# A four-layer graph network on one core: the adjacency build goes from 625 steps to 416 tiles

## The chip, the cores and the metric

The kernel runs on one core of one Trainium2 chip. The metric is the device time of one execution in microseconds (us). A core has five engines that run their own instruction queues and meet at semaphores: TensorE (PE, with its weight loads listed apart as PEld), VectorE (DVE), ScalarE (ACT), GpSimd (POOL) and SyncE (SP).

## The reference

There are 3125 nodes with 128 features and 53125 edges, sorted by their target node `dst`. The network has four layers, each followed by a sum with its input and a layer norm:

```
x = layernorm(x + gin(x))      # four times: relu((x + sum of x[src] over edges into a node) @ W1 + b1) @ W2 + b2
x = layernorm(x + rgcn(x))     # per edge type a mean of x[src] @ W[type], 8 types
x = layernorm(x + attention(x))# per edge a weight, 16 types from 8 bases
x = layernorm(x + gated(x))    # per edge x[src] @ W[type] + bias, gated, 8 types
```

The first of them takes the same sum over edges four times. The kernel therefore builds the adjacency matrix once (entry: the number of edges from a source to a target), adds the identity, and then does each sum as a dense product. The change is in this build.

## The kernel before

The edges stand in 416 tiles of 128, one edge a partition. The matrix `adj` lies in SBUF as bf16, source numbers by their low seven bits on the partitions and by their high bits `h` (25 values) along the row, targets along the row as well.

**Setup** (VectorE lines 1924 to 2026). Targets are cut into fine blocks of 16 nodes (`FB`), 196 of them; two fine blocks are a pair, 98 of them (`PAIRS`). Since a tile can reach over the border of a block, the kernel walks 625 steps (`FSTEPS`), each of which is one tile against one block; the step list (which tile, which block) is worked out from the tiles' last targets by comparisons (`fcmp_m`, `fsel_m`) and by sums on TensorE. From it come, for each step, the key `fkey` of every edge in its block (-1 for an edge of another block), the low source number `flow`, the place of the block among six half banks of PSUM, and, for each group, the number of the pair that must have been cleared. Places and pair numbers are integers in one row of the tile `temp` (`fslot_i`), 32 words for each loop turn.

**Build** (VectorE 2035 to 2044, TensorE 1199 to 1212, ScalarE 1710 to 1730). VectorE makes one-hots in groups of five steps (`FG`), in five buffers (`FNB`): `flo` says which of 128 low source numbers an edge has (one instruction for a group), `foh` which of 400 columns, 25 high source numbers by 16 targets (one instruction a step). TensorE adds `flo` transposed times `foh` into the PSUM place of the block: one matmul of 400 columns a step. Before each turn of 25 steps it loads 30 registers from `temp` (line 1202, places and pair numbers), then in each group waits for the one-hots (`foh_ready`) and for the pair's clearing (`zeroed`). Two blocks, a pair, fill a slot of PSUM; there are three slots. When a pair's last step is through (`fstep_done`, against a number in `ends_i`), ScalarE copies the slot into `adj` (line 1712) and clears it (1716). VectorE adds the identity when nearly all pairs are out (2059), and for the last columns after the last pair (2064).

**Behind the build** come the four dense layers (TensorE 1319 and 1255), and then three passes over the edges, in which GpSimd gathers rows by indirect DMA (line 1001). In the first of these passes TensorE sums tiles too: line 1506 loads the places of four or five tiles, two for a tile, from the tile `temp` again, where they lie in a row of 34 words a turn (`walk1`, 17 tiles a turn, at tiles 0, 4, 8 and 12 of it). So the loads have 8, 8, 8 and 10 registers, and each is followed by as many matmuls (line 1517). The first six turns of that pass and the last are written out, those between are a loop.

Order is kept by hand: each engine's instructions stand in the order of the code, and semaphores are counted. `link` makes VectorE wait for its own last instruction.

Of the kernel before, what the change touches and what calls it, by code (L numbers as in the profile page):

```python
# [79 lines left out]
FG, FNB = 5, 5  # L80
FIT = -(-(TILES + FBLOCKS - 1) // (FG * FNB))
FSTEPS = FIT * FG * FNB
FH = -(-FSTEPS // 2)
FW = 2 * FH
AHEAD = FG * FNB
FROW = 32
# [18 lines left out]
assert max(FSTEPS, TILES, PAIRS) <= COUNT_MASK  # L105
# [49 lines left out]
def gnn(nc, x, src, dst, ea1, ea2, et16, et8, g0w1, g0b1, g0w2, g0b2, g1w, g1root, g1bias,  # L155
        g2w, g2comp, g2aw1, g2ab1, g2aw2, g2ab2, g2upd, g3w, g3bias, g3gw, g3gb, g3loop, out):
    with ExitStack() as ctx:
# [142 lines left out]
        fcmp_m = carve([TQ, TC, FW], BF16)  # L300
        fsel_m = carve([TQ, TC, FW], BF16)
        step_io = carve([P, FW])
        IW = FW + P + TC + 1 + FCOLS
# [9 lines left out]
        bs_f, ts_f = (late_columns(BLOCKS - 3)[:, k * WSTEPS:(k + 1) * WSTEPS] for k in range(2))  # L313
        edge_i = carve([1, 2, WSTEPS + SPT], I32)
# [6 lines left out]
        fbs_f = carve([P, FW])  # L321
        fts_f = carve([P, FW])
        fclamp = carve([P, FW])
        fcount = carve([P, FW])
        pair_i = carve([P, 2, FW], I32)
        pair_f = carve([P, FW])
        slot_i = carve([1, 2, FW], I32)
        slot_f = carve([1, 2, FW])
        assert used[0] <= (BLOCKS - 3) * NA // 2 + LATE and 2 * FB * TURN <= 2 * LATE
# [25 lines left out]
        o1 = FNB * FG * FCOLS // 2  # L355
        o2 = o1 + FNB * FG * P // 2
        o3 = o2 + FCOLS // 2
        foh = feat[:, 0:o1].bitcast(BF16).rearrange("p (g j k) -> p g j k", g=FNB, j=FG)
        flo = feat[:, o1:o2].bitcast(BF16).rearrange("p (g n j) -> p g n j", g=FNB, j=FG)
        col_io = feat[:, o2:o3].bitcast(I16)  # L360
        fkey = feat[:, o3:o3 + FW]
        check_out = feat[0:1, o3 + FW:o3 + FW + CHECKW + 3]
# [4 lines left out]
        assert o3 + FW + CHECKW + 3 <= NP + PARTS3 * NP // 2  # L367

        temp = sb("temp", [P, max(3 * KB, 5 * FW // 2)])
# [3 lines left out]
        fslot_i = temp[0:1, 0:FIT * FROW].bitcast(I32).rearrange("p (i w) -> p i w", i=FIT)  # L373
# [3 lines left out]
        flow = temp[:, 2 * FW:2 * FW + FW // 2].bitcast(BF16)  # L377
# [18 lines left out]
        ends_f = sb("ends_f", [P, 1])  # L396
        node_io = sb("node_io", [P, P])
        node_rep = sb("node_rep", [P, P * FG // 2])
        node_iof = node_rep[:, :].bitcast(BF16).rearrange("p (n j) -> p n j", j=FG)
# [467 lines left out]
        def _(pool):  # L867
            o = 0
            for w, pat, cm in ((FW, [[1, FW]], 0), (P, [[1, P]], 0), (TC, [[1, TC]], TC),
                               (1, [[1, 1]], 1), (FCOLS, [[1, FCOLS]], 0)):  # L870
                nc.gpsimd.iota(iota_i[:, o:o + w], pattern=pat, base=0, channel_multiplier=cm).then_inc(iota_set, 1)
                o += w
# [232 lines left out]
        def _(pe):  # L1105
# [3 lines left out]
            def halves(b):  # L1109
                return [acc[:, (b + h) * KB:(b + h) * KB + FH] for h in range(2)]  # L1110

            pe.wait_ge(sel_ready, 1)
            for h in range(2):
                for c in range(TC):
                    last = nc.tensor.matmul(halves(5)[h], ones_b[:, :],
                                            fcmp_m[:, c, h * FH:(h + 1) * FH], start=(c == 0), stop=(c == TC - 1))
            last.then_inc(walk_ps, 1)
            pe.wait_ge(sel_ready, 2)
# [24 lines left out]
            for n, (bank, numbers) in enumerate(((3, (FINE,)), (1, (FINE, REL, HIGH)), (5, (LOW,)))):  # L1143
                if n == 0:
                    pe.wait_ge(sel_ready, 4)
                    pe.wait_ge(hT_ready, 2)
                for h in range(2):
                    last = selected(halves(bank)[h], numbers, lambda c: fsel_m[:, c, h * FH:(h + 1) * FH])
            last.then_inc(walk_ps, 1)
            pe.wait_ge(sel_ready, 5)  # L1150
            selected(acc[:, 0:STEPS], (FINE, REL), lambda c: sel_m[:, c, :]).then_inc(walk_ps, 1)

            pe.wait_ge(idents_set, len(SCALES))
# [20 lines left out]
            nc.tensor.transpose(acc[0:1, 5 * KB + 384:5 * KB + 384 + P], ends_f[:, :], ident[:, :])  # L1174
# [15 lines left out]
            for b in (1, 2, 3, 4, 5, 0):  # L1190
                if b == 5:
                    pe.wait_ge(ends_set, 2)
                elif b == 0:
                    pe.wait_ge(late_counted, LATE_READ)
                    pe.wait_ge(walk_set, 4)
# [3 lines left out]
            with pe.Fori(0, FIT) as k:  # L1199


                _, vals = nc.values_load_multi_w_load_instructions(
                    fslot_i[0:1, bass.ds(k, 1), 0:AHEAD + FNB].rearrange("p i w -> p (i w)"), engines=[mybir.EngineType.PE],
                    min_val=0, max_val=(2 * FSLOTS - 1) * KB,
                    skip_runtime_bounds_check_because="a fine block number mod 6, times 512; a pair number plus 1")
                places, turns_ = vals[0:AHEAD], vals[AHEAD:]
# [708 lines left out]
        def _(dve):  # L1915
# [91 lines left out]
            def fine_steps(bank):  # L2007
                return acc[:, bank * KB:(bank + 2) * KB].rearrange("p (h s) -> p h s", h=2)[:, :, 0:FH]

# [695 lines left out]
```

## Time and profile before

| | us |
|---|---|
| median of 3 runs (2305.95 to 2307.18) | 2306.28 |
| profiled execution | 2306.99 |
| its span, first to last instruction | 2305.0 |
| TensorE busy (matmuls) | 1468.4 |
| VectorE busy | 974.8 |
| ScalarE busy | 634.7 |
| GpSimd busy | 1361.8 |

The span is one profiled execution; the busy times are sums over it and overlap. In the whole span's chain of waits GpSimd's gathers hold 48% and TensorE 23%, but these belong to the passes; the build lies in the first 270 us and has its own limits. The granted clock of TensorE over the span was 0.799 of full speed.

### The profile page before, as it was taken

Reading aid. Unit: us, or ns where it says so; the run is one execution under the profiler, and the core shown is the slowest. Engines: PE = TensorE matmul, PEld = TensorE weight load, DVE = VectorE, ACT = ScalarE, POOL = GpSimd, SP = SyncE. Lnnn points to the kernel's source line nnn. Section 1 sums busy time; section 2 is a strip of 40 time slices with the busy share of each in tenths; the row PEclk is TensorE's granted clock in tenths of the full one; section 3 lists DMA queues with packets and bytes.
Section 4 is the critical chain, followed back from the end, with each engine's and each line's share of the span. In section 5 each row is a group of like instructions: output and inputs, shape, how many; then the busy total and the mean of one; then the engine's idle time right before and its main releaser. Section 6 shows DMA issues by size and latency. Waiting matters only on the chain.

```text
span 2305.0 us, 32103 instructions
## 1 busy us (share of the span) xinstructions
PE 1468.4 (64%) x7460; PEld 1016.8 (44%) x7585; DVE 974.8 (42%) x2411; ACT 634.7 (28%) x1678; POOL 1361.8 (59%) x1567
## 2 busy tenths in 40 slices
PE   4666699999997777777777355555545433334333
PEld 3333355454555666665665343333333333233232
DVE  9999723131386444444444643333333322222122
ACT  2777400000002333333333444444444000000000
POOL 4000026770003777777777777777777777777775
PEclk8888899999998898899888777667676665656666
DMA  1000001110113333333333222222222222222221
GB/s 30 0 0 0 15 12 10 12 8 1 19 40 107 93 108 96 112 110 93 112 111 119 58 80 80 70 79 79 74 75 80 68 56 56 56 56 56 55 56 46
DMA packets 126220, 137.50 MB, mean 60 GB/s; under 512 B 80273, under 2 KB 97433, under 8 KB 123000
## 3 DMA queue, kind: packets, MB, share of 16 engines
q0 software_dynamic: 40896, 81.94, 13.6%
q1 hardware_dynamic: 85240, 54.54, 7.8%
q8 instruction: 40, 0.66, 0.1%
q14 instruction: 44, 0.36, 0.1%
HBM read 91.88 MB, written 44.52 MB: 59 GB/s over the span
## 4 chain that ended last, share of the span: by engine, by line
POOL 48%; PE 23%; issue 19%; DVE 5%; ACT 3%; DMA 1%; POOLq 1%; DVEq 0%; ACTq 0%
POOL adj L1001 48%; PE acc L1319 17%; PE acc L1211 3%; ACT adj L1712 1%; DVE feat L2042 1%; ACT acc L1716 1%; PE misc L1255 1%; PE acc L1487 0%; PE acc L1590 0%; DVE adj L2633 0%; DMA adj<-table,adj 0%; PE acc L1517 0%; DVE adj L2632 0%; POOLq L997 0%; PE acc L1255 0%
## 5 line engine op out<-in xcount | busy, mean ns | idle before, releaser
L1001 POOL DMA_INDIRECT adj<-table,adj x832 | 795.2, 956 | 253.5 <-issue 252.6
L1590 PE MATMUL acc<-adj 128*128 x1760 | 358.2, 380 | 517.5 <-DMA adj<-table,adj 261.6
L1590 PEld LDWEIGHTS acc<-adj 128*128 128x128 f32 x1760 | 322.0, 280 | 568.7 <-issue 568.6
L1001 POOL DMA_INDIRECT adj<-tablex,adj x416 | 392.9, 944 | 210.8 <-issue 126.4
L1788 ACT ACTIVATE adj<-adj 128x128 f32<-128x128 f32 x832 | 264.1, 389 | 551.6 <-DMA adj<-tablex,adj 282.5
L1319 PE MATMUL acc<-adj,feat 128*128 (+2 forms) x2031 | 401.5, 353 | 10.6 <-issue 6.9
L1517 PE MATMUL acc<-adj 128*128 128x128 f32 x1664 | 251.6, 316 | 116.5 <-ACT adj L1788 104.8
L2030 DVE TENSOR_TENSOR adj<-acc,drel 128x768 f32<-128x768 f32 (+1 forms) x148 | 139.8, 947 | 428.7 <-PE acc L1590 428.4
L1517 PEld LDWEIGHTS acc<-adj 128*128 128x128 f32 x1664 | 237.3, 226 | 155.4 <-issue 155.3
L1319 PEld LDWEIGHTS acc<-adj,feat 128*128 (+1 forms) x2100 | 186.1, 98 | 215.0 <-issue 10.9
L947 POOL TENSOR_TENSOR node_rep<-node_rep,compb 128x128 f32<-128x128 f32 x128 | 58.9, 461 | 324.1 <-DMA node_rep<-in_L_gnn_weight_dram 315.3
L1487 PE MATMUL acc<-adj 128*128 128x512 f32 (+2 forms) x400 | 187.2, 609 | 34.7 <-ACT adj L1803 34.7
L1211 PE MATMUL acc<-feat 128*128 128x400 bf16 x625 | 142.4, 388 | 78.8 <-ACT acc L1716 60.8
L2380 DVE TENSOR_TENSOR adj<-misc,adj 128x512 f32<-128x512 f32 x196 | 130.2, 715 | 68.4 <-PE acc L1517 66.7
L2042 DVE TENSOR_SCALAR feat<-feat 128x400 bf16<-128x400 int16 x625 | 155.8, 313 | 0.0
L1211 PEld LDWEIGHTS acc<-feat 128*128 128x128 bf16 x625 | 78.4, 126 | 143.4 <-issue 126.9
L1765 ACT ACTIVATE adj<-feat 128x4 int32 (+1 forms) x98 | 17.5, 203 | 403.2 <-PE acc L1590 403.2
L1487 PEld LDWEIGHTS acc<-adj 128*128 128x128 f32 x400 | 76.9, 231 | 91.1 <-issue 48.9
L1749 ACT ACTIVATE feat<-acc,l0c 128x512 f32<-128x512 f32 (+1 forms) x28 | 15.6, 634 | 342.7 <-PE acc L1319 276.6
L1712 ACT ACTIVATE adj<-acc 128x800 f32 (+1 forms) x98 | 81.1, 827 | 55.4 <-PE acc L1211 55.1
L2454 DVE TENSOR_TENSOR adj<-acc,adj 128x128 f32<-128x128 f32 x50 | 14.6, 291 | 189.6 <-PE acc L1590 96.0
L1716 ACT ACTIVATE acc<-zerob 128x800 f32<-128x800 bf16 x98 | 82.5, 842 | 9.8 <-ACT adj L1712 1.5
(352 smaller groups left out, 1214.3 us busy)
## 6 DMA issues: line engine op xcount, KB each, us to landing
table<-adj SPq DMA_DIRECT2D x24, 1024.0 KB, 4.3
adj<-table,adj POOLq DMA_INDIRECT x834, 2.5
table<-adj SPq DMA_DIRECT2D x25, 512.0 KB, 2.9
adj<-tablex,adj POOLq DMA_INDIRECT x416, 2.5
table<-adj SPq DMA_DIRECT2D x25, 64.0 KB, 2.0
out_dram<-adj SPq DMA_DIRECT2D x24, 64.0 KB, 1.5
temp<-in_x_dram SPq DMA_DIRECT2D x4, 256.0 KB, 3.2
wrel<-node_rep SPq DMA_DIRECT2D x16, 64.0 KB
```

Source lines behind the costliest of these rows:

```text
L1001: pool.indirect_dma_start(ring[:, p_, 0:D], None, rows_, bass.IndirectOffsetOnAxis(ap=gidx[:, p_:p_ + 1], axis=0)).then_inc(msgs_in[third_ ...
L1211: nc.tensor.matmul(acc[:, bass.ds(places[q * FG + j], FCOLS)], flo[:, q, :, j], foh[:, q, j, :], start=False, stop=True, skip_group_check= ...
L1319: last = nc.tensor.matmul(acc[:, c * KB:c * KB + chunk(c)], x3[:, s, bass.ds(b, 1), :].rearrange("p b f -> p (b f)"), adj[:, bass.ds(b, 1) ...
L1487: nc.tensor.matmul(o, xT1[:, b.r, :], table, start=True, stop=True).then_inc(prod_full[j], 1)
L1517: last = nc.tensor.matmul(acc[:, bass.ds(blk[2 * j + w], P)], ring[:, place_of(1, t, c) + j, 0:D], hot1[:, hot_slot(t, k), z, w * P:(w + 1 ...
L1590: last = nc.tensor.matmul(acc[:, bass.ds(blk[s], width)], hot[:, c, j, :], ring_flat[:, bass.ds(place[s], width)], start=False, stop=True, ...
L1712: nc.scalar.activation(adj[:, :, bass.ds(i * (TURN * 2 * FB) + r * 2 * FB, 2 * FB)].rearrange("p h (k n) -> p h k n", k=2), fslots[r % FSL ...
L1716: nc.scalar.activation(fslots[r % FSLOTS], zerob[:, 0:FCOLS].unsqueeze(1).to_broadcast([P, 2, FCOLS]), ACT.Copy).then_inc(zeroed, 1)
L1788: last = nc.scalar.activation(o, o, ACT.Copy, scale=WEIGHT[ph][:, bass.ds(tiles_from(u, c) + j, 1)])
L2030: return nc.vector.tensor_tensor(o, numbers.unsqueeze(1).to_broadcast([P, n, P]), drel[:, bass.ds(s, n)].unsqueeze(2).to_broadcast([P, n, ...
L2042: last = nc.vector.tensor_scalar(foh[:, q, j, :], col_io, fkey[:, bass.ds(k * (FG * FNB) + q * FG + j, 1)], None, ALU.is_equal)
L2380: nc.vector.tensor_tensor(hot1[:, hot_slot(t, k), 0:n_, :], kind_ps.unsqueeze(1).to_broadcast([P, n_, WIDE]), key1[:, bass.ds(t.num(TPT, j ...
```

## The change

The 625 steps become 416 tiles. A tile is set against two neighbouring blocks at once: its first edge's block and the one behind it. `foh` is now 800 columns wide (the key of an edge is 400 times its block's distance from the tile's first block, plus its place in the block), so an edge is never left out, and each tile gives two matmuls of 400 columns with the same `flo`, into two places. Groups have four tiles and there are four buffers (`FG, FNB = 4, 4`); 104 groups. A group must not span more than two neighbouring pairs; the check on the input that guards this (`check_out`) gets 104 more numbers and moves ahead of the build.

On TensorE the loop is gone: the 104 groups are written out, and each begins with a load of nine registers: eight places and one pair number. They stand in `temp`, at its start, as 104 rows of nine 32-bit words (`fwalk_i`), one row behind the other. Semaphore values for `foh_ready` are constants.

In the setup the step list falls away with its comparisons and sums. The keys are worked out per edge in the edges' own layout (`key_q`) and turned into place by TensorE; places and pair numbers come from the tiles' first targets (`firsts_i`), on one partition; `ends_i` comes from a comparison of first blocks with pair numbers (`ends_m`), summed by TensorE. On ScalarE the copies of tile numbers go ahead of the copies for the later walk.

```diff
-FG, FNB = 5, 5
-FIT = -(-(TILES + FBLOCKS - 1) // (FG * FNB))
+FG, FNB = 4, 4
+FIT = TILES // (FG * FNB)
+FROW, LOADED = 2 * FG + 1, 1
...
-        fslot_i = temp[0:1, 0:FIT * FROW].bitcast(I32).rearrange("p (i w) -> p i w", i=FIT)
+        fwalk_i = temp[0:1, 0:t2].bitcast(I32).rearrange("p (i w) -> p i w", i=FIT * FNB // LOADED)
...
-            with pe.Fori(0, FIT) as k:
-                _, vals = nc.values_load_multi_w_load_instructions(
-                    fslot_i[0:1, bass.ds(k, 1), 0:AHEAD + FNB].rearrange("p i w -> p (i w)"), engines=[mybir.EngineType.PE],
...
-                for q in range(FNB):
-                    pe.wait_ge(foh_ready, k * FNB + (q + 1))
-                    pe.wait_ge(zeroed, turns_[q] & COUNT_MASK)
-                    for j in range(FG):
-                        nc.tensor.matmul(acc[:, bass.ds(places[q * FG + j], FCOLS)], flo[:, q, :, j], foh[:, q, j, :],
-                                         start=False, stop=True, skip_group_check=True).then_inc(fstep_done, 1)
+            for g in range(FIT * FNB):
+                if g % LOADED == 0:
+                    _, walked = nc.values_load_multi_w_load_instructions(
+                        fwalk_i[0:1, g // LOADED, :], engines=[mybir.EngineType.PE], min_val=0, max_val=(2 * FSLOTS - 1) * KB,
...
+                places = walked[g % LOADED * 2 * FG:(g % LOADED + 1) * 2 * FG]
+                pe.wait_ge(foh_ready, g + 1)
+                pe.wait_ge(zeroed, walked[LOADED * 2 * FG + g % LOADED] & COUNT_MASK)
+                for j in range(FG):
+                    nc.tensor.matmul(acc[:, bass.ds(places[2 * j], FCOLS)], flo[:, g % FNB, :, j], foh[:, g % FNB, j, 0:FCOLS],
+                                     start=False, stop=True, skip_group_check=True)
+                    nc.tensor.matmul(acc[:, bass.ds(places[2 * j + 1], FCOLS)], flo[:, g % FNB, :, j], foh[:, g % FNB, j, FCOLS:2 * FCOLS],
+                                     start=False, stop=True, skip_group_check=True).then_inc(fstep_done, 1)
...
-            for c in range(TC):
-                last = nc.vector.tensor_scalar(fcmp_m[:, c, :], step_io[0:TQ, :], tmax[0:TQ, 5, c:c + 1], None, ALU.is_gt)
-            last.then_inc(sel_ready, 1)
...
+            link(nc.vector.tensor_tensor(key_q[:, :].rearrange("q (c p) -> q c p", c=TC), by_tile, by_tile[:, :, 0:1].to_broadcast([TQ, TC, P]),
+                                         ALU.subtract))
+            for c in range(TC):
+                nc.vector.tensor_scalar(ends_m[:, c, :], node_io[0:TQ, 0:PAIRS], ends_at[:, c:c + 1], None, ALU.is_ge)
+            link(nc.vector.scalar_tensor_tensor(key_q[:, :], key_q[:, :], float(FCOLS // FB), parts[:, REL, :], ALU.mult, ALU.add))
+            link(nc.vector.tensor_tensor(key_q[:, :], key_q[:, :], parts[:, HIGH, :], ALU.add))
...
-            for c in range(TC):
-                last = nc.vector.tensor_scalar(fsel_m[:, c, :], fts_f[0:TQ, :], tile_io[0:TQ, c:c + 1], None, ALU.is_equal)
...
-            link(nc.vector.tensor_tensor(fbs_f[:, :], step_io[:, :], fts_f[:, :], ALU.subtract))
-            link(nc.vector.tensor_scalar(fclamp[:, :], fbs_f[:, :], float(FBLOCKS - 1), None, ALU.min))
-            link(nc.vector.tensor_copy(pair_i[:, 0, :], fclamp[:, :]))
-            link(nc.vector.tensor_single_scalar(pair_i[:, 1, :], pair_i[:, 0, :], 1, ALU.arith_shift_right))
-            link(nc.vector.tensor_copy(pair_f[:, :], pair_i[:, 1, :]))
...
+            dve.wait_ge(ends_in, 48)
+            nc.vector.tensor_scalar(turn_q[0:1, 0, :], firsts_i, float(FB), None, ALU.add)
+            link(nc.vector.tensor_single_scalar(first_i, firsts_i, 4, ALU.arith_shift_right))
+            nc.vector.tensor_single_scalar(turn_q[0:1, 1, :], turn_q[0:1, 0, :], 5, ALU.arith_shift_right)
+            for w in range(2):
+                last = nc.vector.tensor_scalar(fine_f[0:1, :, w], first_i, float(w), None, ALU.add)
+            link(last)
...
+            link(nc.vector.tensor_scalar(six_i[0:1, 0, :, :], fine_f[0:1, :, :], 171.0, None, ALU.mult))
+            link(nc.vector.scalar_tensor_tensor(turn_w[0:1, :], in_groups[:, :, 0], 1.0, in_groups[:, :, FG - 1], ALU.add, ALU.min))
+            link(nc.vector.tensor_single_scalar(six_i[0:1, 1, :, :], six_i[0:1, 0, :, :], 10, ALU.arith_shift_right))
+            nc.vector.tensor_scalar(fturn_i, turn_w[0:1, :].rearrange("p (i q) -> p i q", q=LOADED), 1.0, None, ALU.add)
...
+            link(nc.vector.scalar_tensor_tensor(slot_f[0:1, :, :], six_i[0:1, 1, :, :], -2.0 * FSLOTS, fine_f[0:1, :, :], ALU.mult, ALU.add))
+            link(nc.vector.tensor_scalar(fplace_i, slot_f[0:1, :, :].rearrange("p (i t) w -> p i (t w)", i=FIT * FNB // LOADED),
+                                         float(KB), None, ALU.mult))
...
+            by_tiles(flow, 2).then_inc(walk_set, 1)
+            by_tiles(fkey, 1).then_inc(walk_set, 1)
...
-            link(nc.vector.scalar_tensor_tensor(by_halves(fkey), by_halves(fbs_f), -float(FB), fine_steps(1), ALU.mult, ALU.add))
-            nc.vector.engine_nop().then_inc(walk_set, 1)
-            link(nc.vector.scalar_tensor_tensor(fkey[:, :], fkey[:, :], 1.0, fcount[:, :], ALU.add, ALU.mult))
-            link(nc.vector.tensor_scalar(fkey[:, :], fkey[:, :], -1.0, None, ALU.add))
```

## Rows read from the trace of the kernel before

**Rows 1.** The page's span; the chain of waits over the build, share by line.

```profile
span 2305.0 us, 32103 instructions
...
by line: PE acc L1211 31.6%; issue 20.4%; ACT adj L1712 13.7%; DVE feat L2042 13.5%; ACT acc L1716 11.9%; DVE feat L2038 2.4%; DVEq L2042 2.1%; DVE adj L2059 1.1%; ACTq L1712 0.6%; ACTq L574 0.5%; ACTq L573 0.5%; DVEq L2038 0.5%; DVEq L2035
```

**Rows 2.** Window over the build: length, busy us of each engine, granted clock.

```profile
43.40:267.00 223.60, 143.89 (x629) 78.69 (x627) 210.00 (x759) 159.11 (x195) 0.00 (x0) 0.87 0.00 0
```

**Rows 3.** Lines of the build: ns min/median/max, first and last start; waits; ScalarE.

```profile
L1211 PE MATMUL acc<-feat x625: 332/333/541, 46.3 to 265.8; 128*128 128x400 bf16 x157
...
DVE feat L2038 <- PE acc L1211: 13.5, 17, 1.2
...
L1712 ACT ACTIVATE adj<-acc x98: 818/820/838, 47.6 to 266.2; 128x800 f32 x84, 128x800 bf16<-128x800 f32 x14
L1716 ACT ACTIVATE acc<-zerob x98: 841/842/842, 48.6 to 267.1; 128x800 f32<-128x800 bf16 x98
```

**Rows 4.** VectorE's timeline, one group: start, us, instruction.

```profile
46.67 0.54 DVE L2038 TENSOR_TENSOR feat<-node_rep,temp 128x640 bf16<-128x640 bf16 x1
47.13 1.24 DVE L2042 TENSOR_SCALAR feat<-feat 128x400 bf16<-128x400 int16 x5
48.30 0.54 DVE L2038 TENSOR_TENSOR feat<-node_rep,temp 128x640 bf16<-128x640 bf16 x1
```

**Rows 5.** TensorE's timeline, a group and the first behind a loop turn.

```profile
160.88 1.04 PE L1211 MATMUL acc<-feat 128*128 128x400 bf16 x5 [0.65 <-ACT acc L1716]
164.59 1.73 PE L1211 MATMUL acc<-feat 128*128 128x400 bf16 x5 [2.68 <-ACT acc L1716]
```

**Rows 6.** The loop's register load and branch, as in rows 3.

```profile
L1202 PEldq TENSOR_LOAD <-temp x25: 2357/2359/2566, 43.4 to 259.0; - x25
...
L1199 PEldq COMPARE_BRANCH  x25: 83/215/244, 52.5 to 265.4; - x25
```

**Rows 7.** Matmuls of the build in one stretch at the lower clock.

```profile
L1211 PE MATMUL acc<-feat x5: 541/541/541, 147.9 to 149.2; 128*128 128x400 bf16 x5
```

**Rows 8.** Register loads of the first pass, in four short windows.

```profile
L1506 PEldq TENSOR_LOAD <-temp x2: 603/603/603, 735.6 to 737.3; - x2
...
L1506 PEldq TENSOR_LOAD <-temp x1: 1082/1082/1082, 742.0 to 742.0; - x1
...
L1506 PEldq TENSOR_LOAD <-temp x2: 1945/1946/1946, 746.3 to 750.7; - x2
...
L1506 PEldq TENSOR_LOAD <-temp x1: 2434/2434/2434, 763.3 to 763.3; - x1
```

**Rows 9.** Address instructions of the matmuls behind the first of those loads.

```profile
L1517 PEldq FUSED_REGOPS  x8: 37/37/42, 736.4 to 737.2; - x8
```

**Rows 10.** VectorE's timeline over the setup: where the removed stretches begin and end.

```profile
9.03 1.91 DVE L1952 TENSOR_SCALAR adj<-adj,tmax 104x626 bf16<-104x626 f32 x4
...
18.04 0.80 DVE L1967 COPY adj<-acc 128x626 f32<-128x626 f32 x1
...
20.80 0.61 DVE L1973 COPY adj<-acc 128x450 f32<-128x450 f32 x1
...
23.42 0.81 DVE L1978 TENSOR_TENSOR adj<-adj 128x626 f32<-128x626 f32 x1
...
27.67 0.95 DVE L1988 TENSOR_SCALAR adj<-adj 1x900 int32<-1x900 int32 x1
28.55 1.24 DVE L1989 TENSOR_SCALAR adj<-adj 1x626 int32<-1x626 f32 x1
...
35.09 0.60 DVE L1998 CAST adj<-adj 104x512 f32<-104x512 int32 x1
...
38.42 0.80 DVE L2014 CAST temp<-acc 128x626 bf16<-128x626 f32 x1
...
42.06 0.61 DVE L2022 SCALAR_TENSOR_TENSOR drel<-adj,acc 128x440 bf16<-128x440 f32 x1
```

**Rows 11.** VectorE's timeline at the build's end.

```profile
264.55 3.34 DVE L2059 TENSOR_TENSOR adj<-adj,ident 128x3072 bf16<-128x3072 bf16 x1
```

More of the change, by code:

```diff
@@ L104 @@
 CHECKW = 25 + 24 + TILES
-assert max(FSTEPS, TILES, PAIRS) <= COUNT_MASK
+assert max(TILES, PAIRS) <= COUNT_MASK and FSTEPS == TILES
+assert all(f * 171 >> 10 == f // (2 * FSLOTS) for f in range(FBLOCKS + 1))
 assert TQ * TC == TILES and WIDE == 2 * FB * R1 and TURNS == BLOCKS and (BLOCKS - 1) * P < NA <= NP
@@ L320, in gnn @@
         firsts_f, lasts_f = carve([1, TILES]), carve([1, TILES])
[L321 to L329, printed above, removed]
+        first_i = carve([1, TILES], I32)
+        turn_q = carve([1, 2, TILES], I32)
+        turn_w = carve([1, TILES // FG])
+        fine_f = carve([1, TILES, 2])
+        six_i = carve([1, 2, TILES, 2], I32)
+        slot_f = carve([1, TILES, 2])
+        assert used[0] <= (BLOCKS - 4) * NA // 2 + LATE and 2 * FB * TURN <= 2 * LATE
         feat = sb("feat", [P, NP + PARTS3 * NP // 2])
@@ L376, in gnn @@
         assert 3 * TILES <= 3 * KB
-        flow = temp[:, 2 * FW:2 * FW + FW // 2].bitcast(BF16)
+        flow = temp[:, t2:t3].bitcast(BF16)
         l0c = sb("l0c", [P, 2 * D + 2 * LAYERS])
@@ L1107, in _ @@
             pe.sem_inc(xTb_ready, 2)
-            def halves(b):
-                return [acc[:, (b + h) * KB:(b + h) * KB + FH] for h in range(2)]
             pe.wait_ge(sel_ready, 1)
-            for h in range(2):
-                for c in range(TC):
[L1115 to L1118, printed above, removed]
             for c in range(TC):
@@ L1141, in selected @@
                 return last
[L1143 to L1148, printed above, removed]
+            pe.wait_ge(sel_ready, 2)
+            for c in range(TC):
+                nc.tensor.transpose(acc[:, KB + c * TQ:KB + (c + 1) * TQ], key_q[:, c * P:(c + 1) * P], ident[0:TQ, 0:TQ])
+            for c in range(TC):
+                nc.tensor.matmul(acc[0:1, 5 * KB + 384:5 * KB + 384 + PAIRS], ones_b[:, 0:1], ends_m[:, c, :], start=(c == 0), stop=(c == TC - 1))
+            pe.wait_ge(idents_set, len(SCALES))
+            for c in range(TC):
+                last = nc.tensor.matmul(acc[:, 2 * KB + c * TQ:2 * KB + (c + 1) * TQ], parts[:, LOW, c * P:(c + 1) * P], idents[4][:, :],
+                                        start=True, stop=True)
             last.then_inc(walk_ps, 1)
-            pe.wait_ge(sel_ready, 5)
+            pe.wait_ge(sel_ready, 3)
             selected(acc[:, 0:STEPS], (FINE, REL), lambda c: sel_m[:, c, :]).then_inc(walk_ps, 1)
-            pe.wait_ge(idents_set, len(SCALES))
             for n, kind in enumerate((KIND8, KIND16)):
@@ L1700, in _ @@
                                      misc[:, 0:TILES].rearrange("p (c q) -> p c q", c=TC), ACT.Copy).then_inc(tiles_set, 1)
+            act.wait_ge(places_set, 2)
+            for k, by in enumerate((3, RING)):
+                nc.scalar.activation(turn_f[0:1, k, :], turn_i[0:1, k, :], ACT.Copy, scale=-float(by)).then_inc(places_set, 1)
             act.wait_ge(late_counted, LATE_SUMS)
@@ L1933, in _ @@
             o = 0
[L1934 removed]
+            for t, w in ((step_io, WSTEPS), (node_io, P), (tile_io, TC), (part_io, 1), (col_io, 2 * FCOLS)):
                 link(nc.vector.tensor_copy(t[:, :], iota_i[:, o:o + w]))
```

121 lines of the change are left out of this document (51 added, 70 removed).

## The prediction

> **What bounds the kernel now.** I first took the page's span and the chain of waits cut to the adjacency build, then a window over the build, then the single lines of TensorE, VectorE and ScalarE in it. The chain of the build is mixed: 31.6% TensorE's matmuls (L1211), 20.4% issue, 13.7% and 11.9% ScalarE's copies out and clears, 13.5% VectorE's one-hots (L2042) [rows 1]. In the window VectorE is busy 210.0 of 223.6 us, TensorE 143.9, ScalarE 159.1, at a granted clock of 0.87 [rows 2]. So VectorE sets the pace, and it waits for TensorE 17 times, 13.5 us in all; ScalarE needs 0.83 + 0.84 = 1.67 us for each of 98 pairs, 164 us, and is no bound. The 625 matmuls start between 46.3 and 265.8 us [rows 3], so the build's body takes 219.5 us.
>
> VectorE's pace: one group of five steps goes from 46.67 to 48.30, 1.63 us: 0.46 for the table of low numbers and 5 x 0.234 for the block one-hots [rows 4]. 125 x 1.63 = 204, plus the 13.5 of waits, is the 219.5.
>
> TensorE's part of the waits is its loop turn. Inside a turn five matmuls go through in 1.04 us; at the turn it stands still for 2.68 us, and the row blames a ScalarE clear that was done long before [rows 5]. What fills the gap is the load of 30 registers, 2.36 us, and a branch of 0.22 [rows 6]. VectorE runs five groups ahead, so most of it is covered.
>
> **The change part by part.**
>
> *VectorE's one-hots.* 104 groups instead of 125, of four tiles. The block one-hot has 800 columns instead of 400. From rows 4 it costs at least 0.234 (no growth) and at most 0.468 (all of it doubles); the table of low numbers at most its 0.46. A group is then 4 x 0.234 + 0.37 = 1.31 to 4 x 0.468 + 0.46 = 2.33 us. I take the middle, 1.8; whether this counts depends on TensorE.
>
> *TensorE's matmuls.* 832 instead of 625, of the same 400 columns. In a burst five take 1.04 us, the last 0.33 of it [rows 5], so they follow each other at 0.17 to 0.18; a group of eight needs 1.4 us of the array. At the lower clock level (1.2 GHz) the same matmul lasts 0.54 instead of 0.33 and five starts lie 0.33 apart [rows 7]: 2.7 us a group.
>
> *TensorE's issue, the term that decides.* Each group now has its own load of nine registers, and it stands in TensorE's queue between the last matmul of one group and the first of the next: behind it wait eight matmuls, and for those VectorE (for a free buffer) and ScalarE (for a finished pair). What does such a load cost? The 30-register load costs 2.36, 0.079 a register [rows 6]. But the first pass has loads of eight and ten registers by single tile counts (L1506), out of the same tile `temp`, at 34 words a turn. In its first turn, whose rows start at multiples of 32 bytes, eight registers cost 0.603 and ten 1.08. In its second turn all rows lie 136 bytes on, 8 bytes past a multiple of 16, and the very same loads cost 1.946 and 2.434 [rows 8]: 0.243 a register. The pair 0.603 and 1.08 says how it comes together: eight go in fours, and two left over cost (1.08 - 0.603) / 2 = 0.24 each. So a load whose start is a multiple of 16 bytes goes four registers at a time, and any other goes one at a time at 0.243. The old rows were 32 words apart, always the first kind. The new rows are nine words, 36 bytes, apart: only every fourth starts at a multiple of 16. That makes 26 loads of 0.603 + 0.24 = 0.84 and 78 of 9 x 0.243 = 2.19 us, together 193 us against 25 x 2.36 = 59.
>
> The Trainium skill (Runtime: NRT & Kernel Launch, Instruction fetch mechanics) gives about 200 ns a register, "even for bulk", speaking of loads from HBM. The 30-register row, at 79 ns a register, is against it; the second turn's 243 is near it. By it each load would be an estimated 1.8 us, and the time 2380.
>
> What else the queue does in a group: the first pass, which is written out in its first turns with eight matmuls by those registers behind a load, shows it. Loads start at 735.6 and 737.3, 1.7 us apart with 0.60 of load [rows 8], and the address instructions of its eight matmuls run from 736.4 to 737.2, 0.115 apart [rows 9]. So 1.1 us a group stands beside the load. Bounds: 0.92 (eight times 0.115 alone) and 1.25 (one more instruction of 0.115 for the second wait). A group of TensorE's queue is then 0.84 + 1.1 = 1.94 or 2.19 + 1.1 = 3.29 us, in the mean 2.95. That is over VectorE's top (2.33), over ScalarE's pair (1.67 for some 1.06 groups) and over the array even at its lower clock (2.7): the queue becomes the bound, and nothing hides it. The branch that goes (25 x about 0.3 us) is inside this count, as the cycle was taken from written-out code.
>
> *The setup.* VectorE loses the work by 625 steps: 1.91 (L1952), 18.04 to 20.80 (2.76), 23.42 to 27.67 (4.25), 28.55 to 35.09 (6.54), 38.42 to 42.06 (3.64), together 19.1 us [rows 10]. It gains, by the nearest rows there: eight operations on 104 x 512 or less, about 3.3 us (0.80 for 626 columns); on one partition five of 416, four of 832 and three of 104 numbers, 7.2 us (0.95 for 900); two copies out of PSUM, 1.8; one more maximum and a wider column table, 1.0. Sum 13.3; net -5.8. Bounds: -9, and 0 if the one-partition work runs beside GpSimd's as L1989 did (1.24 for 626). The sums over the old step lists on TensorE go too, but VectorE set that stretch. Three moved waits cost nothing: the list of first nodes and GpSimd's checks, for which VectorE now waits ahead of the build, are ready early in the setup, and ScalarE's copies for GpSimd's walk, now behind the tile numbers, have the first twelve pairs of the build as cover. The first load (0.84, an aligned row) also ends before the first one-hots are ready, where now 2.36 ends after them: another -1.0. First matmul at 46.3 - 6.8 = 39.5.
>
> *The end.* VectorE's identity add over most of the matrix, 264.55 to 267.89, ends after the last matmul today [rows 11]; with groups 3 us apart it is done before: -0.7. The layers and passes behind the build start later and are otherwise as before; GpSimd's slices of weights also start at the build's end, ahead of its gathers, and shift with it.
>
> **Sum.** After the first group 103 more: 78 x 3.29 + 25 x 1.94 = 305.1. The last matmul starts 1.2 us into its group: 39.5 + 305.1 + 1.2 = 345.8, against 265.8: +80.0, and -0.7 at the end: +79.3. The profiled execution took 2306.99 us (span 2305.0 and 2 us around it [rows 1]); 2306.99 + 79.3 = 2386.3. That execution lies 0.7 above the median, 2306.28, so I say 2386. The issue term alone moves this by 104 x (-0.18 to +0.15) = -19 to +16, the setup by -3 to +6.
>
> **The rivals.**
>
> *Faster: the load costs by its count alone.* Then all 104 cost 0.84, if the two turns of rows 8 differ by something else, as DMA traffic that the build does not have. A group takes 1.94: 103 x 1.94 = 199.8, the last matmul starts at 240.5, -25.3 - 0.7: 2280. It is decided at a load of about 1.09 us, where the two kernels are equal. For it: the 30-register loads are cheap in this very stretch. Against it: 603 and 1946 repeat to a nanosecond or two in rows of the same instruction. If VectorE's one-hots then really doubled (2.33 a group) it would be 2321 instead. The Trainium skill speaks for this rival too: the same page and section says that taken branches are expensive and written-out code is preferred; the row prices such a turn at 0.2 to 0.3 us [rows 6].
>
> *Only rows 8 bytes off are slow.* The trace shows no start 4 or 12 bytes past a multiple of 16. If those 52 were as fast as aligned ones: 26 x 3.29 + 77 x 1.94 = 234.9, which ends at 275.6: +9.8 - 0.7: 2315. An odd word is no better placed than an even one, so this is unlikely.
>
> *Cheap loads, but the array at its lower clock throughout.* 832 x 0.333 = 277 us, ending at 317: +51 - 0.7: 2357. Now the lower clock follows the 2.7 us gaps; with cheap loads there would be none so long.
>
> **How the numbers follow.** Forecast 0.82; faster rival 0.10; half of the rows 0.04; lower clock 0.02; some mixture that lands within 0.2% (4.6 us, about what a measurement of this kernel tells from no change) 0.02. The likeliest gives 2386; its own range, from the issue and setup bounds, is 2364 to 2408. With the lower-clock case taken in, 2356 to 2408 holds about 8 in 10. Slower 0.88, same 0.02, faster 0.10.
>
> **What would show it.** Right: in the build, TensorE's loads stand in two sorts, 26 near 0.84 and 78 near 2.19 us, and the distance of groups follows a period of four; VectorE idles about 40% of the build, waiting for L1211's successor; the first matmul starts near 39.5 us and the last near 346. Wrong: all loads under 1 us (rival one), or VectorE busy throughout the build. The setup step is wrong if the first matmul starts after 43 us.

## The result and the profile after

The changed kernel takes 2391.1 us in the median of 8 runs (2389.98 to 2395.63), the kernel before 2305.2 (2302.46 to 2307.18): a ratio of 1.0377, 95% interval 1.0365 to 1.0388, slower. The profiled execution took 2391.04 us, with a span of 2389.3. Against the execution profiled before, whose span was 2305.0, it is 84.3 us longer, and that divides so:

| stretch, us | before | after | difference | predicted |
|---|---|---|---|---|
| span's start to the build's first matmul | 46.34 | 42.82 | -3.5 | -6.8 |
| first to last matmul of the build | 219.43 | 309.16 | +89.7 | +86.8 |
| last matmul of the build to first of the layers | 7.24 | 7.67 | +0.4 | -0.7 |
| from there to the span's end | 2031.99 | 2029.65 | -2.3 | 0 |

First the build as a whole, in the window and in the waits of the changed kernel (columns as in [rows 2] and [rows 3]; the waits: us in total, times, longest):

```profile
42.80:351.90 309.10, 163.93 (x831) 94.91 (x832) 185.82 (x522) 161.68 (x193) 0.00 (x0) 0.98 0.00 1
```

```profile
PEld acc L1203 <- issue: 189.1, 111, 2.5
ACT adj L1706 <- PE acc L1205: 141.3, 97, 7.7
DVE feat L2026 <- PE acc L1205: 117.2, 97, 1.6
PE acc L1203 <- ACT acc L1710: 96.8, 56, 1.9
```

VectorE, which was busy 210.0 of 223.6 us and waited 13.5 [rows 2, 3], now waits 117.2 us for TensorE, and ScalarE 141.3. TensorE's weight loads wait 189.1 us for "issue", that is for nothing the profile shows as work. The fourth row blames ScalarE's clears (L1710) for 96.8 us of the matmuls' idle time, which lies beside the weight loads' and does not add to it. At 37 of these 56 places the clear had ended before the load did, at 17 at most 0.13 us after it, so there the name is only the last semaphore that the profile sees. At the other two it ended 0.76 us after the load.

Where it was, the register loads say (ns min/median/max, first and last start). The first row is all of the build's, the second is a window with two of them:

```profile
L1196 PEldq TENSOR_LOAD <-temp x104: 840/2166/2187, 39.7 to 348.4; - x104
...
L1196 PEldq TENSOR_LOAD <-temp x2: 842/1504/2166, 110.4 to 113.7; - x2
```

All 104 loads fetch nine registers. 26 of them take about 0.85 us (the first 1.05) and 78 about 2.17; together 191.4 us. In TensorE's timeline the two sorts show as gaps (in brackets: idle time before the instruction, and who is named as its end):

```profile
100.19 0.36 PE L1203 MATMUL acc<-feat 128*128 128x400 bf16 x1 [1.73 <-ACT acc L1710]
102.79 0.36 PE L1203 MATMUL acc<-feat 128*128 128x400 bf16 x1 [1.06 <-ACT acc L1710]
106.20 0.36 PE L1203 MATMUL acc<-feat 128*128 128x400 bf16 x1 [1.86 <-ACT acc L1710]
...
114.79 0.36 PE L1203 MATMUL acc<-feat 128*128 128x400 bf16 x1 [0.41 <-issue]
```

102.79 and 114.79 stand behind loads of 0.85, the other two behind loads of 2.17. At 100.19 the load had ended at 99.95 and the clear that is named at 99.39: the load decided. 114.79 shows what a short load leaves, 0.41 us. At 102.79 the name is true: the load was done at 101.90, the clear at 102.66. This place and 305.16 are the two. Four neighbouring groups make one period: one short, three long (the distances of their starts are 1.95 and three times about 3.28 us in the median).

### The profile page after: what moved, and what is told of

Same layout as the page of the kernel before. It is cut to its first block, busy times and chain, and to the rows that moved or that the text cites. A ratio compares the mean times of both kernels' runs of the same rounds, so it can differ in the third digit from the quotient of the medians.

```text
span 2389.3 us, 32020 instructions
## 1 busy us (share of the span) xinstructions
PE 1493.8 (63%) x7630; PEld 1034.8 (43%) x7755; DVE 949.6 (40%) x2174; ACT 638.6 (27%) x1678; POOL 1357.6 (57%) x1567
## 4 chain that ended last, share of the span: by engine, by line
POOL 46%; PE 24%; issue 19%; ACT 5%; DVE 3%; DMA 1%; POOLq 1%; ACTq 0%; DVEq 0%
POOL adj L1003 46%; PE acc L1313 17%; PE acc L1203 3%; PE acc L1205 2%; ACT adj L1706 2%; ACT acc L1710 2%; PE misc L1249 1%; DMA adj<-tablex,adj 1%; PE acc L1584 1%; DMA adj<-table,adj 0%; DVE adj L2620 0%; ACT adj L1782 0%; DVE adj L2619 0%; PE acc L1249 0%; POOLq L999 0%
## 5 line engine op out<-in xcount | busy, mean ns | idle before, releaser
L1203 PE MATMUL acc<-feat 128*128 128x400 bf16 x416 | 143.3, 344 | 147.2 <-ACT acc L1710 96.8
L2030 DVE TENSOR_SCALAR feat<-temp,feat 128x800 bf16<-128x800 int16 x416 | 149.1, 420 | 0.0
L1205 PE MATMUL acc<-feat 128*128 128x400 bf16 x416 | 140.9, 339 | 0.0
L1203 PEld LDWEIGHTS acc<-feat 128*128 128x128 bf16 x416 | 47.5, 114 | 200.7 <-issue 189.1
L1706 ACT ACTIVATE adj<-acc 128x800 f32 (+1 forms) x98 | 82.0, 837 | 141.3 <-PE acc L1205 141.3
L1481 PEld LDWEIGHTS acc<-adj 128*128 128x128 f32 x400 | 78.2, 234 | 91.6 <-issue 49.3
```

Source lines behind the costliest of these rows:

```text
L1203: nc.tensor.matmul(acc[:, bass.ds(places[2 * j], FCOLS)], flo[:, g % FNB, :, j], foh[:, g % FNB, j, 0:FCOLS], start=False, stop=True, skip ...
L1205: nc.tensor.matmul(acc[:, bass.ds(places[2 * j + 1], FCOLS)], flo[:, g % FNB, :, j], foh[:, g % FNB, j, FCOLS:2 * FCOLS], start=False, sto ...
L1481: nc.tensor.matmul(o, xT1[:, b.r, :], table, start=True, stop=True).then_inc(prod_full[j], 1)
L1706: nc.scalar.activation(adj[:, :, bass.ds(i * (TURN * 2 * FB) + r * 2 * FB, 2 * FB)].rearrange("p h (k n) -> p h k n", k=2), fslots[r % FSL ...
L2030: last = nc.vector.tensor_scalar(foh[:, q, j, :], col_io, fkey[:, bass.ds(k * AHEAD + q * FG + j, 1)], None, ALU.is_equal)
```

## The experiments

In all of them "theory one" is the prediction's: a load that starts at a multiple of 16 bytes fetches four registers at a time, every other load one at a time.

### Rows of eight words: every load on a multiple of 16 bytes

The block numbers get a table of their own, eight words a group, and the pair numbers another, of which one load fetches four for four groups.

```
-        fwalk_i = temp[0:1, 0:t2]...(i=FIT * FNB // LOADED)
+        AT, EACH, OF_PLACES = 0, 1, 2 * TILES
+        fplaces = temp[0:1, AT:AT + OF_PLACES].bitcast(I32)
+        fturns = temp[0:1, AT + OF_PLACES:AT + OF_PLACES + FIT * FNB].bitcast(I32)
...
+                if g % FNB == 0:
+                    _, turns_ = ...load(fturns[0:1, g:g + FNB])
+                if g % EACH == 0:
+                    _, walked = ...load(fplaces[0:1, g * 2 * FG:(g + EACH) * 2 * FG])
```

> The changed kernel with its places in rows of eight words, 32 bytes apart, from the start of the tile, so that every group's load starts at a multiple of 16 bytes; the pair numbers follow behind and are loaded four at a time, every fourth group. Theory one (a load that starts at a multiple of 16 bytes goes four registers at a time, any other one at a time): 104 loads of eight near 0.60 us and 26 of four near 0.32; a group of TensorE's queue takes 0.60 + (0.32 + 0.06) / 4 + 1.14 = 1.83 us (1.14 is what stood beside the load in the changed kernel's trace), 103 of them 188.5, so the last matmul starts near 232 instead of 352 us and the time is about 2272, under the kernel before. Rival (the address has no part in it, 26 loads are short for another reason, as what else runs beside them): most loads stay at 0.243 us a register, 1.95, and the time stays within some 25 us of 2391.

Measured: 2284.6 us (2283.9 to 2285.7), ratio to the kernel before 0.9911, interval 0.9895 to 0.9928. It was run again beside later kernels:

> The version with rows of eight again, beside the next two: 2284 to 2286.

Measured: 2287.5 us (2283.4 to 2289.1), ratio 0.9910 (0.9897 to 0.9924). So the same kernel, with the same work in every other engine, is about 105 us faster than the changed one and about 20 faster than the one before. Its loads:

```profile
L1202 PEldq TENSOR_LOAD <-temp x104: 585/590/600, 40.3 to 242.6; - x104
...
L1198 PEldq TENSOR_LOAD <-temp x26: 330/334/520, 39.7 to 236.9; - x26
```

Together 70.2 us instead of 191.4. The build's body takes 202.8 us. The forecast was some 12 us too low. Of the 103 distances between groups, 16 are over 2.3 us, 2.58 in the mean, against 1.84 for the others: 16 x 0.74 = 11.9 us. One of them, in TensorE's timeline and in ScalarE's:

```profile
113.36 0.35 PE L1209 MATMUL acc<-feat 128*128 128x400 bf16 x1 [0.55 <-ACT acc L1716]
117.64 0.36 PE L1209 MATMUL acc<-feat 128*128 128x400 bf16 x1 [1.06 <-ACT acc L1716]
```

```profile
115.74 0.84 ACT L1712 ACTIVATE adj<-acc 128x800 f32 x1 [0.98 <-PE acc L1211]
116.67 0.84 ACT L1716 ACTIVATE acc<-zerob 128x800 f32<-128x800 bf16 x1
```

The group before 117.64 started at 115.04. Its first matmuls end a pair, which ScalarE has waited for; it copies the pair out from 115.74 and clears its slot until 117.51, and only then the next group may begin. Here the releaser's name is true: matmul, copy, clear, matmul in a row, 2.60 us, though the load costs 0.59. The changed kernel has the same 2.60 us from 100.19 to 102.79; elsewhere its loads hid it.

### The same tables, four bytes on

```
-        AT, EACH, OF_PLACES = 0, 1, 2 * TILES
+        AT, EACH, OF_PLACES = 1, 1, 2 * TILES
```

> As rows32, but all rows lie one word further on, so that no load starts at a multiple of 16 bytes (all start 4 bytes past one). Theory one: 104 loads near 8 x 0.243 = 1.95 us and 26 near 0.97, a group 1.95 + 1.03 / 4 + 1.14 = 3.34, the last matmul near 388 us, the time about 2427, slower than the changed kernel. Rival: as rows32.

Measured, in a single run: 2426.1 us, 141 more than at offset 0 for four bytes of address. The loads:

```profile
L1202 PEldq TENSOR_LOAD <-temp x104: 1927/1933/1952, 41.0 to 382.3; - x104
...
L1198 PEldq TENSOR_LOAD <-temp x26: 996/999/1197, 39.7 to 372.1; - x26
```

Eight registers cost 1.93 (0.242 each) instead of 0.59, four 1.00 instead of 0.33. Theory one holds: a group takes 3.31 us in the mean, where 3.34 was forecast, and the total fits to a microsecond. The rival by which only rows 8 bytes off are slow is out: these are 4 bytes off. 158 matmuls of this build ran at the lower level of TensorE's clock (granted 0.90), and it cost nothing: behind groups with five or more of them the next one starts 3.04 us later, behind groups without one 3.05. The queue is the bound here, and the array has time to spare.

### The kernel before, its table four bytes on

```
-        fslot_i = temp[0:1, 0:FIT * FROW]
+        fslot_i = temp[0:1, 1:1 + FIT * FROW]
```

> The kernel before with its rows of places and pair numbers one word further on in the tile: the loop, the 625 steps and the 30 registers a turn stay. Theory one: each load goes from 2.36 to 30 x 0.243 = 7.3 us; a turn of TensorE's queue is then at least 7.3 + 25 x 0.115 + 1.5 = 11.7 us instead of 8.8, so 25 turns are 290 us instead of 220, and the time is about 2375. Rival (the old loads were short because there were many registers in each): no change, 2306.

Measured, in a single run: 2441.8 us. The 30-register load of [rows 6] goes from 2.36 to this:

```profile
L1202 PEldq TENSOR_LOAD <-temp x25: 7066/7071/7270, 43.5 to 386.9; - x25
```

That is 0.236 a register. The old kernel was fast because its rows start at multiples of 16 bytes, not because it loads 30 at once. The rise, 136 us, is twice what was expected. The first matmul comes 4.7 us later. The gap in front of the first matmul of a turn grew from 3.01 to 7.72 us (median distance of starts), all of the extra 4.71, 24 times, 113 us, of which the other gaps gave back 9. VectorE's lead of five groups covered nothing of the load's rise. The matmuls' own distances grew by another 26 us: 317 instead of 157 took over 0.45 us, at a granted clock of 0.73 in the build instead of 0.88. How much of these 26 us a steady clock would have saved is not shown.

### Loads of 12 and 11 registers

```
-                        fplaces[0:1, g * 2 * FG:(g + EACH) * 2 * FG]
+                        fplaces[0:1, g * 2 * FG:min((g + EACH) * 2 * FG + 4 - g % 2, OF_PLACES)]
```

Rows of eight words, from which an even group loads 12 and an odd one 11; the surplus is not used.

> As rows32, but with each row three or four words of the next are loaded as well and not used: 12 registers for even groups, 11 for odd ones. Theory one (fours, and what is left over one at a time): 12 cost three fours, 0.80 to 0.85 us, and 11 cost two fours and three single ones, 0.60 + 0.73 = 1.33: the longer load is the cheaper. In the mean 0.49 more than rows32, 104 x 0.49 = 51 us: about 2323. Rivals: a cost by the number of registers alone would give 12 more than 11; a cost that rises when a load crosses a 32-byte border would make both slow, 2.7 and more.

Measured, in a single run: 2327.6 us. Two neighbouring loads, the second of 12 registers:

```profile
L1202 PEldq TENSOR_LOAD <-temp x1: 1322/1322/1322, 100.2 to 100.2; - x1
...
L1202 PEldq TENSOR_LOAD <-temp x1: 845/845/845, 102.7 to 102.7; - x1
```

The 12-register loads take 0.85 us, the 11-register ones 1.32: one register fewer costs 0.47 more. Fours at 0.26 each, and a rest of three at 0.24 each (0.59 + 3 x 0.243 = 1.32). So the price goes by start and by rest, and not by the count. That the total fits the forecast 2323 is partly luck: over the rows of eight the loads grew by 50.5 us, as expected, but the build's body by 41 only, and the forecast for the rows of eight had been 12 too low.

### One load for four groups, written out and as a loop

`EACH = 4`: 32 block numbers in one load, 26 times; then the same with a loop of 26 turns around four groups.

```
-        AT, EACH, OF_PLACES = 0, 1, 2 * TILES
+        AT, EACH, OF_PLACES = 0, 4, 2 * TILES
...
-            for g in range(FIT * FNB):
+            with pe.Fori(0, FIT) as k:
```

> As rows32, but the places of four groups in one load of 32 registers, 26 of these. Theory one: eight fours, 2.17 us, so with the pair numbers (2.17 + 0.32 + 0.12) / 4 + 1.08 = 1.73 us a group against VectorE's 1.69: both are about equally late, the last matmul starts near 223 us, the time is about 2261 to 2264. If instead a load's cost went by registers alone at what rows32 shows for eight, it would be the same as rows32.

> As rows32_four, but TensorE's part is a loop of 26 turns of four groups instead of being written out. If the branch costs what the trace of before shows (0.2 to 0.3 us, with its address work some 0.5 a turn), it is 26 x 0.5 = 13 us later than rows32_four if nothing covers it, and less where VectorE is the later one: 2262 to 2276. If writing out was worth more than that (code that has to be fetched again behind each branch), over 2280.

Measured: 2327.8 us written out (ratio 1.0098, 1.0081 to 1.0115) and 2351.6 as a loop (1.0204, 1.0187 to 1.0221). The first misses by 65 us, and it is 43 slower than one load a group, with less load in all: 26 loads of 2.13 and 26 of about 0.33, 64.2 us against 70.2. The timeline and the windows of the written-out one show both reasons (windows: columns as in [rows 2]):

```profile
120.77 0.36 PE L1209 MATMUL acc<-feat 128*128 128x400 bf16 x1 [2.19 <-DVE feat L2036]
...
122.12 0.54 PE L1211 MATMUL acc<-feat 128*128 128x400 bf16 x1
122.45 0.54 PE L1209 MATMUL acc<-feat 128*128 128x400 bf16 x1
...
127.42 0.36 PE L1209 MATMUL acc<-feat 128*128 128x400 bf16 x1 [0.47 <-ACT acc L1716]
...
131.02 0.36 PE L1209 MATMUL acc<-feat 128*128 128x400 bf16 x1 [2.06 <-ACT acc L1716]
```

```profile
120.70:124.40 3.70, 3.63 (x12) 1.83 (x13) 0.93 (x3) 0.84 (x1) 0.00 (x0) 0.56 0.00 0
124.40:128.90 4.50, 3.97 (x21) 2.18 (x19) 4.26 (x13) 4.05 (x5) 0.00 (x0) 0.98 0.00 0
```

After standing for 2.2 us TensorE runs ten matmuls at the lower level of its clock, 0.33 us apart instead of 0.17 (granted 0.56 in this stretch), and then at the upper. It does not happen behind every load: of the 20 gaps of 2.39 to 2.54 us between starts behind a load, 15 were followed by it, and none of the five shorter ones (1.79 to 2.09). Over the build 157 matmuls last over 0.45 us, 24.5 us in all; with one load a group there were 8, 1.3 us. Here this is time lost: the stretches from load to load with such matmuls last 10.13 us in the mean, those without 8.47. That is 23 of the 43 us. The other 20 are gaps: 78.2 us beyond the matmul pace against 58.2, of which 25 stand behind a load (2.40 between starts in the median, 54 us in all) and the rest before groups like 127.42, where TensorE has come so close to ScalarE's three slots that it waits there, and then stops for the load again. My 2261 to 2264 had counted the load against averages, as if four groups of buffers would level it out.

The loop adds 23.8 us for 26 turns, 0.92 a turn where at most 0.5 was expected. The distance of starts across a turn grows from 2.40 to 3.12, 18 of the 24 us. The Trainium skill (Runtime: NRT & Kernel Launch, Instruction fetch mechanics) says that a taken branch whose target lies outside the pages at hand has to wait for a fetch, and that kernels prefer full unrolling where possible. The written-out kernel is the faster of these two; that such a fetch is in the 0.92 us is not shown by any row. For the change it decided nothing, as its loads grew by 132 us, over five times as much.

### One load for two groups

`EACH = 2`, loads of 16 registers.

> The version with rows of eight, but one load of 16 registers for each two groups (1.12 us each by the fours, 52 of them, instead of 104 of 0.59), and the four pair numbers for each four groups as there. Sum of loads as before within 3 us. Theory A (the 43 us that one load for four groups lost came from the length of the single stall: after 2.4 us without a matmul the granted clock falls and 12 matmuls go at 0.33 us, and the ring of four buffers does not cover it): a stall of 1.2 to 1.5 us stays at full clock, as the stalls of 1.32 us did in the version with 12 and 11 registers, so fewer than 20 matmuls at 0.54 us, body 198 to 208 us, time 2280 to 2290. Rival B (fewer and larger loads lose by their number, a third of the way for each doubling): 2300 to 2308.

Measured: 2289.95 us (2289.5 to 2293.5), ratio 0.9928 (0.9913 to 0.9944). 52 loads of 1.10 us, no matmul over 0.45 us, granted clock 1.00, body 205.3 us. Theory A holds for the total and the clock, rival B is out: from one group to two the body grew by 3 us, from two to four by 41. With gaps of up to 1.5 us between starts the clock stayed up. The expectation's "after 2.4 us the clock falls" is too strong, as the 15 of 20 above show.

### GpSimd out of VectorE's way

A wait in GpSimd's queue holds its walk for the later passes back until two one-hot groups of the build are out.

```
             WHOLE = (TURNS - 1) * SPT
+            pool.wait_ge(foh_ready, 2)
```

On the changed kernel:

> The changed kernel, with GpSimd's last part of the walk for the passes held back until two groups of one-hots are ready. It tests why the setup shrank by less than I said: VectorE's first one-hot came at 40.83 us instead of 37.7. Theory A (VectorE's instructions are stretched where GpSimd works beside them): the casts and the compare at 34 to 38 us get shorter (0.6 us for the cast that took 1.35), the first matmul starts 1 to 2 us before 42.8, the time is about 2390. Theory B (the added instructions are simply dearer than the rows I took): the first matmul stays at 42.8.

Measured, in a single run: 2393.2 us, within the changed kernel's own spread. First matmul 40.81 instead of 42.82. The same two casts of VectorE in the changed kernel and in this one:

```profile
34.40 1.08 DVE L1999 TENSOR_SCALAR late<-tile 128x15 f32<-128x15 int32 x2
35.40 1.35 DVE L2001 CAST adj<-adj 104x512 f32<-104x512 int32 x1
```

```profile
34.41 0.21 DVE L2000 TENSOR_SCALAR late<-tile 128x15 f32<-128x15 int32 x2
34.54 0.41 DVE L2002 CAST adj<-adj 104x512 f32<-104x512 int32 x1
```

So GpSimd beside them cost the setup 2.0 us. Whether the kernel is better for it was then tried where VectorE counts more, on the rows of eight:

> Rows of eight, and GpSimd's walk for the later passes waits until two one-hot groups of the build are out, so that it does not run beside VectorE's last steps of the setup. Theory A (those steps are stretched by GpSimd's work beside them; in the look at the nine-register kernel the first matmul came 2.0 us sooner): first matmul near 40.8, 1.5 to 2.5 us less in all, 2282 to 2283. Rival B (GpSimd's delayed work then comes late to somebody behind the build, as the look's 2393.2 beside 2391.1 may say): 2285 to 2288.

Measured: 2292.8 us (2290.4 to 2293.6), 5.3 more than 2287.5 for the rows of eight beside it. The first matmul comes 2.2 us sooner, the last 3.8 later. The timelines of GpSimd and of VectorE:

```profile
42.17 23.90 POOL L926 TENSOR_SCALAR walk_i<-adj 1x72 int32<-1x72 f32 x1 [11.62 <-DVE feat L2037]
...
70.24 1.55 POOL L935 TENSOR_SCALAR walk_i<-adj 1x450 int32<-1x450 f32 x1
```

```profile
64.28 1.42 DVE L2037 TENSOR_SCALAR feat<-temp,feat 128x800 bf16<-128x800 int16 x4
65.75 0.42 DVE L2033 TENSOR_TENSOR feat<-node_rep,temp 128x512 bf16<-128x512 bf16 x1
66.09 3.51 DVE L2037 TENSOR_SCALAR feat<-temp,feat 128x800 bf16<-128x800 int16 x4
...
69.86 2.15 DVE L2037 TENSOR_SCALAR feat<-temp,feat 128x800 bf16<-128x800 int16 x4
```

An operation on 72 numbers, 1.53 us in the rows of eight, takes 23.9 us beside VectorE's one-hots. It ends at 66.07, just behind VectorE's first pause of the build (0.06 us before 65.75). In the changed kernel with the same wait VectorE pauses sooner, 0.27 us before 49.23, and the operation ends at 49.32, after 7.0 us. Once it is through, GpSimd's next ones hold VectorE up: 3.51 us for 1.42 of work. The Trainium skill (SBUF — State Buffer, SBUF: two separate sides) says that GpSimd and VectorE, the latter in a mode with two ports or with two inputs from SBUF, share a port pair as an exclusive lock, held for a whole instruction. The stretched rows fit that in both directions; that the lock is the cause is not shown.

What the build lost came through a third engine. Behind its first twelve pairs ScalarE waits for the end of GpSimd's walk (`act.wait_ge(places_set, 6)`), which now comes at 71.79. ScalarE and TensorE:

```profile
65.70 0.84 ACT L1713 ACTIVATE adj<-acc 128x800 bf16<-128x800 f32 x1 [0.41 <-PE acc L1212]
...
73.06 0.84 ACT L1713 ACTIVATE adj<-acc 128x800 f32 x1 [5.59 <-issue]
```

```profile
74.97 0.52 PE L1210 MATMUL acc<-feat 128*128 128x400 bf16 x1 [5.82 <-ACT acc L1717]
```

ScalarE stands for 5.59 us, until GpSimd is done and its own next load (0.78 us, from 71.98) is through; meanwhile no slot is cleared, and the starts of two matmuls lie 6.15 us apart. VectorE, held up itself, had this group ready at 65.69 and the next at 69.61, and cost nothing. So the build lost what the setup had gained, and more.

> Both: loads of 16 registers for two groups and GpSimd's walk behind the second group. If both theories A hold: 2 us less than the version with loads of 16 alone, 2278 to 2288. If the delayed walk is late for somebody: no less than that.

Measured: 2293.05 us (2287.8 to 2296.4), against 2289.95 without the wait. In the profiled executions the first layer matmul comes 2.05 us sooner (253.60 against 255.64), here GpSimd's operation took 17.2 us, its walk ended at 65.15, ScalarE stood for 0.44 us behind its twelfth pair, and no matmul was held up for long. In the medians the gain isn't there. What the delayed walk costs behind the build stays open. The rows of eight without it are the best version that was run.

## Why the prediction came out as it did

- **The loads**, the term that decides: 26 x 0.84 + 78 x 2.19 = 193 predicted, 191.4 measured. The reading of [rows 8], four at a time from multiples of 16 bytes and otherwise one by one, is shown by two kernels moved by four bytes, and its second half, the single price of a rest, by the loads of 12 and 11. The total alone would not have told it from one price for every register, for which the prediction gives 2380; the same nine registers at 0.85 and at 2.17 do.
- **Beside the load**: 1.1 us a group predicted from [rows 9], 1.14 measured ((309.2 - 191.4) / 103). The body came out 2.9 us longer than forecast.
- **VectorE's group**: 1.8 taken, bounds 1.31 and 2.33, measured 1.69. The one-hot of 800 columns costs 0.338 us, 1.44 times that of 400. VectorE is idle 40% of the build, as said (busy 185.8 of 309.1 us), and 117 us of that it waits for TensorE. In the rows of eight it is nearly the pace: 1.7 a group when nothing else holds.
- **The setup step was mis-sized.** The first one-hots were to come 5.8 us sooner and came 2.6 sooner; the first matmul was forecast at 39.5 and came at 42.8, just inside the 43 set as the sign of failure. Two terms were too small. Work on the key table took 4.5 us (14.79 to 19.32) where 3.3 was said, and the one-partition stretch 9.6 (22.57 to 32.16) where 7.2 was said: 3.6 us together, of which the rest of the setup gave back 0.4. The rows of after:

```profile
15.66 1.67 DVE L1958 TENSOR_SCALAR adj<-node_io,adj 104x98 bf16<-104x98 f32 x4
...
17.96 1.33 DVE L1960 TENSOR_TENSOR adj<-adj 104x512 f32<-104x512 f32 x1
...
22.85 0.72 DVE L1971 TENSOR_SCALAR adj<-adj 1x416 int32<-1x416 int32 x1
23.61 0.36 DVE L1972 TENSOR_SCALAR adj<-adj 1x416 int32<-1x416 int32 x1
...
26.29 0.98 DVE L1978 SCALAR_TENSOR_TENSOR adj<-adj 1x104 f32<-1x104 int32 x1
...
29.62 1.93 DVE L1983 SCALAR_TENSOR_TENSOR adj<-adj 1x832 f32<-1x832 int32 x1
```

  The same operation, a shift of 416 numbers, takes 0.72 and 0.36, and 104 numbers take 0.98: priced by columns from a 900-column row of [rows 10], such work comes out too cheap. That GpSimd's work beside it is the reason is shown for the last casts only (2.0 us); for this stretch it was not tried.
- **The end step was wrong in sign**: -0.7 said, +0.4 measured. The identity add ends at 352.43, 0.1 us behind the last matmul and not before it, as forecast; that costs nothing, because the last pair comes out later still. The last two pairs now come out one behind the other, from 351.40 to 353.92:

```profile
349.07 3.36 DVE L2046 TENSOR_TENSOR adj<-adj,ident 128x3072 bf16<-128x3072 bf16 x1 [5.95 <-ACT adj L1706]
...
351.40 0.84 ACT L1706 ACTIVATE adj<-acc 128x800 bf16<-128x800 f32 x1 [1.34 <-PE acc L1205]
...
351.98 0.33 PE L1205 MATMUL acc<-feat 128*128 128x400 bf16 x1
...
352.32 0.84 ACT L1710 ACTIVATE acc<-zerob 128x800 f32<-128x800 bf16 x1
353.10 0.82 ACT L1706 ACTIVATE adj<-acc 128x800 bf16<-128x800 f32 x1
...
354.02 0.23 DVE L2051 TENSOR_TENSOR adj<-adj,ident 128x64 bf16<-128x64 bf16 x1 [1.59 <-ACT adj L1706]
```

  A clear stands between the two copies in ScalarE's queue; VectorE's last add waits for the second. The cover went from one engine to another, and the step asked only about the first.
- **Behind the build** -2.3 us, forecast as unchanged. It is not explained here; the rows of eight, run twice, differ there by 4 us between two profiled executions.
- **The lower clock** was a rival with 2%, for cheap loads. In the changed kernel 23 matmuls took over 0.45 us, all before 54 us, 3.2 us more than at the upper level; in the one before it was 157, and 24.7 us. That is not what the clock cost. The changed kernel with GpSimd's walk held back has one such matmul, and its body is 308.96 us against 309.16; in the kernel before, the 15 turns with such matmuls last 9.13 us in the mean and 7 without them 8.66 (its first and last turns left out). The step left the change of clock out and lost little by it: the queue bounds the build, and the 1.1 us a group beside the load were taken from traced cycles that hold the array's time too.

Two small readings of the prediction are off and enter no sum: 125 x 1.63 and 13.5 make 217 us and not the 219.5 of the build before, and the branch of [rows 6] takes 0.22 us in the median and 0.24 at most, not 0.2 to 0.3.

The misses of setup (+3.3), body (+2.9), end (+1.1) and what lies behind (-2.3) add to 5.0 us: 84.3 instead of 79.3.

## What to carry to other kernels

TensorE's register loads from SBUF have a price by address: put each row that its queue loads on a multiple of 16 bytes and make it a multiple of four registers long, in two tables if one odd word would break both. Cut a load no coarser than the buffers around it can level: about the same microseconds in pieces of 2.5 us cost 43 us more here than in pieces of 0.6. And work moved "behind" an engine's critical stretch must be looked at beside what that engine does next, and for every queue that waits for its result.

## What the runs showed that I had not expected

- The granted clock fell behind some long gaps of TensorE and not behind others. It stayed at the upper level with gaps of up to 1.5 us between starts (loads of 12 and 11, loads of 16: granted 1.00), and with three gaps of 2.06 in four groups (the changed kernel behind 54 us). With one gap of 2.4 in four groups it fell behind 15 of 20; with one of 2.9 and three of 1.8, in the tables four bytes on, behind 13 of 25. So the length of the gap alone does not decide it; what else does stays open.
- What matmuls at the lower level cost depends on what bounds the build: 1.66 us for ten of them with one load for four groups, nothing where each group waits for its load.
- One GpSimd operation on 72 numbers took 23.9 us beside back-to-back one-hots of VectorE, and 1.5 elsewhere. Who paid for it was ScalarE, whose queue waited for the end of that walk, and TensorE behind it.
- A turn of a written loop cost TensorE 0.92 us in all, where its branch row [rows 6] had shown 0.22 in the median, 0.24 at most.
